# One new order of the five engines' instruction lists, from the setup to slot 5, in a gated cross-attention and ternary feed-forward kernel

## What was changed

The change moves calls within the lists of all five engines between the setup and slot 5. Calls keep their arguments, and the functions they call are as before; the same waits guard the same data. The loop from slot 6 on and the end are untouched. Among the moves: SyncE loads the first context tile ahead of the first tile of x and of the query weight, and the value and output weights ahead of several small vectors; TensorE does the constant row (eight fp32 matmuls) before the first scores instead of after them, and several `warm` groups stand later; VectorE takes the first context maximum ahead of the first statistics of x; the pieces of the ternary work stand between other calls than before on ScalarE and VectorE; GpSimd adds the constant to the rows of x in single calls instead of pairs. The diff, cut to the first part of each engine's list (SyncE, TensorE, ScalarE, VectorE, GpSimd):

```diff
@@ -380,100 +380,100 @@
                 if s >= 0 and t >= 3:
                     transpose_x1(s)
 
+            load_context(0, 0)
+            load_weight(0, wq_t)
+            load_small(gain_in, gains, gain_in_ready)
             load_x(0, 0)
-            load_weight(0, wq_t)
-            load_context(0, 0)
             load_weight(1, wk_t)
+            load_weight(2, wv_t)
+            load_small(qk_norm, norm_q, nq_in_ready)
+            load_small(kb_sb, k_b, kb_in_ready)
+            load_weight(3, wo_t)
+            load_small(qb_sb, q_b, qb_in_ready)
+            load_small(vb_col, v_b, vb_in_ready)
+            load_small(nk_in, norm_k, nk_in_ready)
+            load_ternary(0)
+            load_context(2, 0)
+            load_x(2, 2)
+            load_context(1, 1)
             load_x(1, 1)
-            load_small(kb_sb, k_b, kb_in_ready)
-            load_small(nk_in, norm_k, nk_in_ready)
-            load_small(qb_sb, q_b, qb_in_ready)
-            load_weight(2, wv_t)
-            load_small(vb_col, v_b, vb_in_ready)
-            load_weight(3, wo_t)
-            load_small(qk_norm, norm_q, nq_in_ready)
-            load_ternary(0)
-            load_small(gain_in, gains, gain_in_ready)
-            load_x(2, 2)
             load_ternary(1)
-            load_context(1, 1)
-            load_context(2, 0)
+            load_small(ob_in, o_b, ob_in_ready)
+            transpose_k(0)
             transpose_q(0)
+            transpose_x(1)
+            transpose_p(0, 0)
+            load_ternary(2)
+            transpose_p(0, 1)
             load_x(3, 3)
-            transpose_k(0)
-            load_ternary(2)
-            load_small(ob_in, o_b, ob_in_ready)
-            transpose_p(0, 0)
...
@@ -749,104 +749,104 @@
             spread_weight(0, up_b)
             first_rows()
             spread_weight(1, up_b)
-            warm(3)
             project_first(q_ps, xt_hi, xhi_ready, xt_lo, xlo_ready, 0, q_done)
             spread_weight(2, up_b)
+            project_first(k_ps, ct_hi, chi_ready, ct_lo, clo_ready, 1, k_done)
+            constant_row()
+            spread_weight(3, up_ps)
+            spread_context(1, up_ps[:, P:2 * P])
+            ternary_pair(0)
+            project_first(v_ps, ct_hi, chi_ready, ct_lo, clo_ready, 2, v_done)
+            scores(0)
+            warm(3)
             warm(4)
             warm(6)
-            project_first(k_ps, ct_hi, chi_ready, ct_lo, clo_ready, 1, k_done)
-            spread_weight(3, up_ps)
-            project_first(v_ps, ct_hi, chi_ready, ct_lo, clo_ready, 2, v_done)
-            spread_context(1, up_ps[:, P:2 * P])
-            ternary_pair(0)
+            next_keys(0)
             ternary_pair(1)
-            scores(0)
-            constant_row()
-            next_keys(0)
             next_queries(0)
             next_values(0)
             values(0)
-            warm(5, 1)
+            ternary_pair(2, 1)
             next_context(0)
-            ternary_pair(2, 1)
+            scores(1)
             ternary_pair(3, 1)
-            warm(5, 1)
-            warm(4, 1)
-            scores(1)
             ternary_pair(4, 1)
             project_out(0)
             next_keys(1)
             next_queries(1)
-            next_values(1)
+            warm(5, 1)
+            warm(5, 1)
+            warm(4, 1)
             values(1)
-            next_context(1)
             ternary_pair(5, 2)
             ternary_pair(6, 2)
+            next_context(1)
+            next_values(1)
+            scores(2)
             ternary_pair(7, 2)
-            scores(2)
             project_out(1)
             next_keys(2)
             next_queries(2)
...
@@ -1117,27 +1117,27 @@
                 squares(g, 3, 3)
 
             weight_sum(0)
+            gains_of()
+            weight_hi(0)
             x_hi_first()
-            weight_hi(0)
+            weight_sum(2)
             weight_hi(1)
-            weight_sum(2)
             context_hi(0, 0)
             weight_sum(3)
             weight_hi(2)
+            ternary_sign(0)
+            square_sum(0, q_raw, qraw_ready, q_ss, qss_ready, kss_ready, 0)
+            square_sum(0, k_raw, kraw_ready, k_ss, kss_ready, qss_ready, 1)
             ternary_abs(0)
-            square_sum(0, q_raw, qraw_ready, q_ss, qss_ready, kss_ready, 0)
             ternary_abs(1)
+            ternary_sign(1)
+            k_hi(0)
+            q_hi(0)
             ternary_abs(2)
             ternary_abs(3)
             v_hi_of(0)
-            square_sum(0, k_raw, kraw_ready, k_ss, kss_ready, qss_ready, 1)
-            q_hi(0)
-            k_hi(0)
-            ternary_sign(0)
-            gains_of()
             x_hi(1)
             raw_scale(0)
-            raw_scale(1)
             context_hi(1, 1)
             weight_hi(3)
             exps(0, 0)
@@ -1145,169 +1145,169 @@
             exps(0, 1)
             exps(0, 2)
             probs_hi(0, 1)
+            exps(0, 3)
             probs_hi(0, 2)
-            exps(0, 3)
             probs_hi(0, 3)
-            ternary_sign(1)
-            ternary_sign(2)
             key_squares(1)
...
@@ -1711,241 +1711,241 @@
                 nc.vector.memset(tmp_c[:, 1:2], 0.0).then_inc(out_free[1], 16)
 
             constants()
-            x_stats(0, 0, 1)
-            attention_constants()
             context_max(0, 0, 1)
             context_top(0, up_b)
+            x_stats(0, 0, 1)
             weight_scale(0, up_b)
             weight_max(1)
             x_lo_first()
             weight_scale(1, up_b)
             key_unscale()
+            query_unscale()
+            context_scale(0, 0)
             weight_lo(0)
-            context_scale(0, 0)
             weight_lo(1)
             weight_scale(2, up_b)
+            q_out(0)
             context_lo(0, 0)
-            query_unscale()
-            q_out(0)
             norm_top()
+            value_bias()
+            attention_constants()
+            k_out(0)
             weight_lo(2)
-            k_out(0)
             context_max(1, 1, 1)
+            weight_scale(3, up_ps)
+            context_top(1, up_ps[:, P:2 * P])
             x_stats(1, 1, 1)
-            weight_scale(3, up_ps)
-            value_bias()
-            q_lo(0)
-            context_top(1, up_ps[:, P:2 * P])
-            v_lo_of(0)
             k_lo(0)
             output_constants()
+            q_lo(0)
+            exp_scale_of()
+            constant_row()
+            next_context(2)
             context_scale(1, 1)
-            ternary_clip(0)
-            exp_scale_of()
-            ternary_mask(0)
-            ternary_signed(0)
-            next_context(2)
+            v_lo_of(0)
+            x_lo(1)
             context_lo(1, 1)
-            ternary_final(0)
             score_tops(0)
             probs_lo(0, 0)
-            x_lo(1)
             next_rows(2)
-            constant_row()
+            weight_lo(3)
             probs_lo(0, 1)
+            ternary_clip(0)
+            k_out(1)
+            ternary_signed(0)
             probs_lo(0, 2)
             probs_lo(0, 3)
+            q_out(1)
             ternary_clip(1)
-            k_out(1)
-            weight_lo(3)
-            q_out(1)
+            ternary_mask(0)
             next_rows(3)
+            k_lo(1)
+            x_lo(2)
+            q_lo(1)
             attention(0, 0)
+            ternary_signed(1)
             attention(0, 1)
-            k_lo(1)
+            v_lo_of(1)
+            context_top(2)
+            context_scale(2, 2)
+            ternary_final(0)
+            attention_lo(0)
+            score_tops(1)
+            ternary_clip(2)
+            ternary_clip(3)
+            context_lo(2, 0)
             ternary_mask(1)
-            q_lo(1)
-            context_top(2)
-            ternary_signed(1)
-            ternary_clip(2)
-            v_lo_of(1)
+            probs_lo(1, 0)
+            ternary_signed(2)
+            probs_lo(1, 1)
...
@@ -2119,65 +2119,65 @@
             identity()
             x_norm(0, 0)
             norm_product()
+            k_rms_of(0)
             k_weight(0)
             q_norm(0)
-            k_rms_of(0)
             x_norm(1, 1)
+            rows_plus_constant(0, 0)
             x_norm(2, 2)
-            rows_plus_constant(0, 0)
             k_weight(1)
             k_rms_of(1)
             q_norm(1)
             x_norm(3, 3)
             rows_plus_constant(1, 1)
-            rows_plus_constant(2, 2)
-            x1_norm(0, 0)
+            k_weight(2)
             k_rms_of(2)
             q_norm(2)
-            k_weight(2)
-            x1_norm(1, 1)
+            x1_norm(0, 0)
             k_weight(3)
             k_rms_of(3)
+            rows_plus_constant(2, 2)
+            x1_norm(1, 1)
+            q_norm(3)
+            x_norm(4, 0)
+            x_norm(5, 1)
             rows_plus_constant(3, 3)
-            x_norm(4, 0)
-            q_norm(3)
-            x_norm(5, 1)
-            rows_plus_constant(4, 0)
-            rows_plus_constant(5, 1)
```

(185 more changed lines are left out.)

265 lines of the change are left out of this document (112 added, 153 removed).

## The program it belongs to

```python
def _ternary_weight(w, group_size):           # group_size = 64
    wb = w.astype(jnp.bfloat16)
    wg = wb.reshape(-1, group_size)
    scale = jnp.clip(jnp.mean(jnp.abs(wg), axis=-1, keepdims=True), 1e-08, None)
    q = jnp.clip(jnp.round(wg / scale), -1.0, 1.0)
    qs = (q * scale).reshape(w.shape).astype(w.dtype)
    return w + jax.lax.stop_gradient(qs - w)

q = rms_norm(linear(x, q_w, q_b), norm_q_w).reshape(B, L, NH, HD)
k_img = rms_norm(linear(ctx_img, k_img_w, k_img_b), norm_k_img_w).reshape(B, -1, NH, HD)
k = rms_norm(linear(ctx_txt, k_w, k_b), norm_k_w).reshape(B, -1, NH, HD)
v = linear(ctx_txt, v_w, v_b).reshape(B, -1, NH, HD)
v_img = linear(ctx_img, v_img_w, v_img_b).reshape(B, -1, NH, HD)
img_x = attention(q, k_img, v_img)
txt_x = attention(q, k, v)
out = (txt_x + img_x).reshape(B, L, DIM)
# the attention returns linear(out, o_w, o_b)

w1 = _ternary_weight(W_fc, GROUP)
h = jnp.einsum('bsd,hd->bsh', x, w1)
h = jnp.square(jax.nn.relu(h))
hn = _rms_norm(h)
w2 = _ternary_weight(W_proj, GROUP)
# the feed-forward returns jnp.einsum('bsh,dh->bsd', hn, w2)

x = x + jnp.tanh(g_xattn[0]) * _L0_xattn_ref(_layernorm(x, axis=-1), ctx_2048, ...)
x = x + jnp.tanh(g_ffn[0]) * _L0_ffn_ref(_layernorm(x, axis=-1), W_fc, W_proj)
```

## The kernel as it stood

| what | value |
|---|---|
| time, median of 3 runs | 944.68 us (942.75 to 948.52) |
| span of the profiled execution | 945.4 us |
| TensorE busy | 894.8 us, 95% |
| ScalarE busy | 775.4 us, 82% |
| VectorE busy | 715.2 us, 76% |
| GpSimd busy | 572.2 us, 61% |

### Its profile

One profiled execution on the slowest core, in us unless ns is written; L12 is line 12 of the kernel. 1 busy time (PEld: TensorE's weight loads), 2 busy tenths in 40 slices (PEclk: granted clock), 3 DMA queues, 4 the chain that ended last, 5 costly groups with the idle time before them and its releaser, 6 DMA issues. The chain is left out here.

```text
span 945.4 us, 22870 instructions
## 1 busy us (share of the span) xinstructions
PE 894.8 (95%) x7958; PEld 535.9 (57%) x7958; DVE 715.2 (76%) x1448; ACT 775.4 (82%) x1559; POOL 572.2 (61%) x616
## 2 busy tenths in 40 slices
PE   5677798999999999999999999999999999999998
PEld 2333455466656656656656655556566656556664
DVE  6999999888877778878877778778777778776301
ACT  6888888888888888888888887888888888888673
POOL 1341436657676665657676665757676665757664
PEclk9797999999999999999999999999999999999999
DMA  9558874666666567666667665656765576755300
GB/s 360 141 96 206 201 157 79 113 112 124 120 128 118 110 121 124 123 118 119 120 127 127 100 122 112 122 115 126 121 135 112 105 128 117 127 91 97 68 24 34
DMA packets 319747, 115.80 MB, mean 122 GB/s; under 512 B 305168, under 2 KB 305168, under 8 KB 318096
## 3 DMA queue, kind: packets, MB, share of 16 engines
q1 hardware_dynamic: 319632, 114.34, 61.0%
HBM read 30.67 MB, written 8.39 MB: 41 GB/s over the span
## 5 line engine op out<-in xcount | busy, mean ns | idle before, releaser
L537 PE MATMUL up_pair<-ft,w 128*128 128x256 f16 x960 | 214.5, 273 | 0.2 <-DMA ft<-x_rows 0.2
L538 PE MATMUL up_pair<-ft,w 128*128 128x256 f16 x960 | 214.5, 273 | 0.0
L996 ACT ACTIVATE score_ps<-score_ps,exp_bias,exp_scale 128x128 f32<-128x128 f32 x512 | 189.9, 468 | 4.5 <-DVE exp_bias L1494 4.3
L2025 POOL TENSOR_TENSOR hh_sum<-hh_sum,hh_sb 128x512 f32<-128x512 f32 x112 | 159.1, 1421 | 49.5 <-ACT hh_sb L954 45.2
L552 PE MATMUL mix_ps<-w,big 128*128 128x512 bf16 x448 | 170.0, 380 | 0.7 <-DVE pt L1525 0.7
L553 PE MATMUL mix_ps<-w,big 128*128 128x512 bf16 x448 | 169.8, 379 | 0.0
L2015 POOL TENSOR_TENSOR big<-h_sb,big 128x512 f16<-128x512 f32 x128 | 149.4, 1167 | 25.1 <-POOL big L2015 9.1
L1970 POOL TENSOR_TENSOR ln_rstd<-ln_in,minus_half 128x1 f32<-128x1 f32 x64 | 36.9, 577 | 175.2 <-issue 145.2
L1327 DVE TENSOR_TENSOR p_rows<-score_ps,p_rows 128x512 f16<-128x512 f32 x128 | 85.5, 686 | 50.3 <-ACT p_rows L878 49.5
L878 ACT ACTIVATE p_rows<-score_ps 128x512 f16<-128x512 f32 x128 | 76.0, 639 | 40.1 <-DMA pt<-p_rows 39.8
L927 ACT ACTIVATE h_sb<-up_pair,relu_scale 128x512 f32<-128x512 f32 x120 | 81.7, 681 | 30.1 <-PE up_pair L538 29.8
(11 more groups left out here) (215 smaller groups left out, 2179.1 us busy)
## 6 DMA issues: line engine op xcount, KB each, us to landing
x_sb<-in_x SPq DMA_DIRECT2D x32, 256.0 KB, 3.1
ctx_sb<-in_ctx_t SPq DMA_DIRECT2D x32, 256.0 KB, 4.2
out<-out_sb SPq DMA_DIRECT2D x32, 256.0 KB, 2.3
big<-in_w_fc_t SPq DMA_DIRECT2D x4, 1024.0 KB, 5.3
big<-in_w_proj_t SPq DMA_DIRECT2D x4, 1024.0 KB, 5.9
pt<-p_rows SPq DMA_TRANSPOSE x128, 3.2
big<-in_wq_t SPq DMA_DIRECT2D x1, 1024.0 KB, 4.9
big<-in_wk_t SPq DMA_DIRECT2D x1, 1024.0 KB, 7.1
```

The source lines that it names most:

```text
L537: nc.tensor.matmul(dst[:, half], w, ft[i][:, c, :], start=(c == 0), stop=False)
L538: last = nc.tensor.matmul(dst[:, half], w, ft[i][:, C + c, :], start=False, stop=(c == C - 1))
L996: last = nc.scalar.activation(rows, rows, ACT.Exp, scale=exp_scale[:, :], bias=exp_bias[:, 4 * b + u:4 * b + u + 1])
L2025: nc.gpsimd.tensor_tensor(hh_sum[:, :], hh_sum[:, :], hh_sb[f % 2][:, :], ALU.add).then_inc(hsum_ready, 1)
```

## Measured

Run time stayed within half a per cent, down by 0.35%.

The kernel after the change takes 941.57 us (median of 20 runs, 939.82 to 945.28), the kernel before 944.94 us in the same comparison (median of 20; one of these took 1860.5 us, which hardly moves the median). The ratio is 0.9965, with a 95% interval of 0.9954 to 0.9976: 3.4 us or 0.35% faster, clear of the noise and within 1%. The profiled executions stand 5.1 us apart (945.4 and 940.3 us), so the two traces differ by 1.7 us more than the medians do.

A forecast was written before the change was run, and what follows sets the result against it. VectorE was taken to bound the stretch before 185 us; 2 to 4 us of idle time plus 2 to 3 us of stretched operations, less perhaps 2 us of new wait, gave 2 to 5 us: 941.0 us, range 934.5 to 947.0.

The forecast's parts named there:

- The part that can't move: From 185 us on, TensorE busy 752.8 of 760.4 us, lists unchanged: should stay at about 760 us.
- The bound: Ahead of 185 us VectorE, the fullest engine (busy 148.4 of 160 us from 25 us on), bounds the stretch.
- The term for the stretched operations: VectorE's bias operations and ternary masks, long beside GpSimd operations: keeping them apart may take back 2 to 3 of about 8 us.
- The term for idle time: VectorE idles 7.1 us before 25 us and 11.6 us after; better placing may take perhaps 2 to 4 us of it.
- some new wait: In the changed stretch, a list in a fixed order always finds a new wait, perhaps 2 us, set against the gains.
- The other side: Before 185 us: first scores some 3 us late, or TensorE longer at the lower clock; time ends near 948 us.

## Review

### Why the prediction was right, and which of its terms were off

**The part that can't move.** The prediction said that the work behind the changed lists, about 760 us from 185 us on, stays as it is. It did: from the first score matmul of slot 6 to the end it took 749.1 us before and 748.7 us after. All of the gain was made ahead of it.

**The bound.** The prediction took VectorE to be what bounds the stretch. The strongest test added eight GpSimd operations of 128x1024 that nobody reads, where GpSimd stood idle. They stretched VectorE's busy time by 10.2 us, and the kernel took 9.3 us longer (950.86 us against 941.57). What lengthens VectorE's operations there goes into the time nearly whole; at most 3.4 us of the 9.3 could be the lower clock of those runs (34.9 us at half speed instead of 28.1). VectorE is not the only bound of the stretch, though: with only the matmuls that nobody reads moved in the kernel before, its busy time was 1.6 us shorter and the kernel 4.4 us slower, through 5.1 us more idle time.

**The main cause.** The same 383 VectorE operations up to slot 6 take 170.45 us instead of 175.76 us, because fewer of them run into a GpSimd operation; this is where the gain of 3.4 us (4.6 us between the traces) lies, since VectorE's idle time did not shrink. In the kernel before, bias operations of 0.23 us lasted 1.26 and 0.60 us, up to the end of the GpSimd addition that ran beside them. Added up, the excess over the shortest of each form went from 9.3 to 3.5 us. A run that changes only this kind of meeting supports this as the cause: in the kernel before, two waits that keep GpSimd's pairs of additions away from the biases of slots 1 and 3 took VectorE's busy time to that point down by 3.0 us and the time by 1.9 us (ratio 0.9981, 0.9966 to 0.9996), with every list in its old order and the mean clock unchanged at 0.92. Only 1.2 us of the busy time saved there is that of the two pairs, which met other operations in slot 3; the rest is other GpSimd operations that met VectorE at other moments. How much of the 3.4 us the shorter operations carry was not measured by undoing them in the kernel after.

The Trainium skill states this on its page "SBUF — State Buffer", section "SBUF: two separate sides": VectorE and GpSimd share one port pair as an exclusive lock, which the first comer holds for its whole instruction while the other "fully blocks"; VectorE needs it in a two-port mode, or with two SBUF inputs against a GpSimd operation that reads SBUF. The trace agrees: the small bias operations (one SBUF input; the trace does not name their mode) ended 0.02 to 0.03 us behind the addition, or took their 0.23 us where they started first; products with two SBUF inputs went from 0.68 to 1.15 us; and maxima and differences that read PSUM kept 0.68 us beside a running addition.

**The term for the stretched operations was too small.** The prediction saw 8 us of them and counted on 2 to 3 us. The excess was 9.3 us, and 5.3 us of busy time went. The step that was mis-sized is the share: it was set at about a third with no row behind it, while a look at which GpSimd operation stood beside each long one (two pairs of constant additions, the first sums of hidden rows) would have shown how few moves it takes.

**The term for idle time had the wrong sign.** The prediction took 2 to 4 us from better placing and set 2 us against it for some new wait, so 0 to 2 us of gain in all. VectorE's idle time up to slot 6 went from 20.54 to 21.25 us, a loss of 0.7 us. The step that was mis-sized is the new wait: ahead of the score maxima there are 4.0 us where there were 0.2, while all other idle time fell by 3.1 us. The earlier first loads did not help: VectorE's idle time in the first 25 us is 7.1 us before and 7.2 us after, and the first scores start at 34.6 us instead of 35.0. So the traces give 5.3 + 3.1 - 3.8 = 4.6 us and the medians 3.4 us, where the prediction had 2 to 3, 2 to 4 and 2 us for the same terms. That the total came out so close is partly luck: the gain from shorter operations and the new wait were both too small, and the two errors have opposite signs.

**The other side.** The way to a slower kernel was that first scores start 3 us late or TensorE stays longer at its lower clock. Neither came: the first scores are 0.5 us earlier, and the mean granted clock up to slot 6 rose from 0.92 to 0.94, 30.7 us at half speed before and 23.9 us after. (The prediction read a mean of 0.90 over 160 us as up to 16 us at half speed; it is twice that, and 16 us is what is lost by it.) The trace of the kernel after is better in this than its runs: over all runs the launch had 28.1 us at half speed, against 30.7 us in the kernel before. These 2.6 us are 1.3 us of TensorE's work, so the clock can carry 1.3 us of the 3.4 us at most, if it costs only what TensorE loses by it. With only the matmuls that nobody reads put back to their old places the kernel took 943.22 us, 1.6 us more, with overlapping intervals, and not for the clock: its runs had 22.3 us at half speed. But moving them to their new places in the kernel before cost 4.4 us (949.46 against 945.03 us) instead of giving any, with 40.1 us at half speed. Their place is worth something only within its own order.

**What stays open.** Restoring the two pairs of constant additions in the kernel after cost nothing (941.04 us), but there they met VectorE at other moments and its busy time rose by 0.55 us only, and its idle time fell by 3.05 us for a reason that was not found. Which engine's list or which slots hold the rest of the gain could not be told either: with the new order up to slot 2 and the old one behind it the kernel took 952.5 us, the other way round 958.6 us, both slower than either whole, through 8 and 15 us of new idle time on VectorE.

### What to carry to other kernels

Where VectorE is the fullest engine, compare each of its operations with the shortest of the same form: a long one counts as busy time, but part of it is a wait for GpSimd, and that part can be won by moving the GpSimd operation, as two waits did here for 1.9 us. Look afterwards at what the moved operation meets in its new place. Judge two schedules at a point where both have done the same number of operations, and split the difference into busy and idle time; here that gave -5.3 and +0.7 us, where the start of a single slot moved by anything from -4.0 to +2.7 us. A tuned order is a whole: either half of the better one, and the places of its idle matmuls taken over into the old one, were 4 to 14 us slower than the old one.

### What the runs showed of the hardware

The cost of a meeting depends on its moment as well as on its length. The same pair of GpSimd additions beside the same row of maxima and biases stretched VectorE by 1.4 us when it started 0.02 us ahead of the first bias (1.26 and 0.60 us instead of 0.23 each), and by 0.65 us when it started 0.05 us behind (0.23, 0.52 and 0.59 us). Beside maxima and biases, additions of 1.04 us cost mostly 0.26 us a piece, and additions of 2.12 us 1.22 to 1.34 us a piece: close to the length less the 0.86 us that one maximum and one bias take, since a maximum runs on while GpSimd works. Beside ternary products the same additions cost 0.85 and 1.9 us a piece.

The wait goes both ways. With a ternary product of VectorE under way, one of GpSimd's long additions took 2.68 us instead of 2.12; and the pair that met the low part of the context took 3.04 us instead of 2.48. In both engines the wait stands inside the reported duration, as busy time.

An operation on 4 columns was hit as hard as one on 1024: in the kernel before, the bias operations of 128x4 held 5.8 of the 9.3 us of excess up to slot 6, and the rest fell on operations of 512 and 1024 columns.
